# Heads' rows scaled by ScalarE instead of VectorE in the edge loop of a graph network's last layer, with the first answer moved

### What does this kernel compute?

```python
def _agg(entity_emb, relation_emb, head, tail, relation_type):
    head_emb, tail_emb = entity_emb[head], entity_emb[tail]
    rel_emb = relation_emb[relation_type]
    ricci = _l2_normalize(tail_emb + rel_emb)
    hyper_head = expmap0(head_emb)
    hyper_tail = expmap(tail_emb, hyper_head)
    hyper_rel = expmap(rel_emb, hyper_head)
    res = project(mobius_add(hyper_tail, hyper_rel))
    res = jax.nn.relu(logmap(res, hyper_head) + ricci * 1e-07)
    sums = jnp.zeros(...).at[head].add(res)
    counts = jnp.zeros(...).at[head].add(1.0)
    return sums / jnp.clip(counts, 1.0, None)[:, None]
```

### Which lines change?

ScalarE multiplies heads' rows by `kA`, tile by tile, for all quarters but the last four of each hop; for those VectorE does it as before. `kA` lies in SBUF instead of PSUM. VectorE's first addition no longer waits for the tails by a semaphore of their own, since ScalarE scales a quarter's heads after its tails. ScalarE gives its first answer of a step ahead of the scaling of heads and kinds of the fourth quarter, where the kinds of that quarter came ahead of the answer before.

```diff
-    kB, kC = (two(n, [P, M], F32) for n in ("coef_b", "coef_c"))
+    kA, kB, kC = (two(n, [P, M], F32) for n in ("coef_a", "coef_b", "coef_c"))
...
-    names, kA = near_dve[:, 0:BN], [near_dve[:, BN + s * M:BN + (s + 1) * M] for s in range(2)]
+    names = near_dve[:, 0:BN]
...
+        def scale_heads(u):
+            s, t = turn(u)
+            for k in range(t.start, t.stop):
+                h = pr[s][:, k, 0:D]
+                a.activation(h, h, ACT.Copy, scale=kA[s][:, k:k + 1]).then_inc(heads_scaled, 1)
...
             if not first:
                 scale_tails(p)
+                scale_heads(p)
                 scale_kinds(p)
                 scale_tails(p + 1)
+                scale_heads(p + 1)
                 scale_kinds(p + 1)
                 scale_tails(p + 2)
                 scale_tails(p + 3)
                 relu(p)
+                scale_heads(p + 2)
                 scale_kinds(p + 2)
                 relu(p + 1)
+            answer(j, 0)
+            if not first:
+                scale_heads(p + 3)
                 scale_kinds(p + 3)
-            answer(j, 0)
...
-            tt_(p_, p_, kA[s][:, t].unsqueeze(2).to_broadcast([P, GQ, D]), MUL)
-            v.wait_ge(tails_scaled, (u + 1) * GQ)
-            v.wait_ge(l.sem, l.done())
+            if u < QUARTERS - QN:
+                v.wait_ge(heads_scaled, (u + 1) * GQ)
+            else:
+                tt_(p_, p_, kA[s][:, t].unsqueeze(2).to_broadcast([P, GQ, D]), MUL)
+                v.wait_ge(tails_scaled, (u + 1) * GQ)
+                v.wait_ge(l.sem, l.done())
             tt_(out, out, p_, ADD)
```

More of the change, by code:

```diff
@@ L2133, in edge_loop3 @@
     near_dve = st.enter_context(nc.psum_tensor(fresh("beside3"), [P, 512], F32))
-    names, kA = near_dve[:, 0:BN], [near_dve[:, BN + s * M:BN + (s + 1) * M] for s in range(2)]
+    names = near_dve[:, 0:BN]
     got = [st.gather_sem(fresh(f"got3{r}")) for r in range(TAILS)]
     keyed = [st.sem(fresh(f"keyed{r}")) for r in range(HOTS)]
-    squared, rooted, kinds_last, mixed = sem("squared"), sem("rooted"), sem("kinds_last"), sem("mixed3")
+    squared, rooted, kinds_last, heads_scaled, mixed = sem("squared"), sem("rooted"), sem("kinds_last"), sem("heads_scaled"), sem("mixed3")
     (shaped, cleared, near_made, near_full, near_taken, coefs, tails_scaled, kinds_scaled, summed, positive, sum_made, added, asked, answered) = (
```

### Where does the old version spend its time?

One profiled execution on the slowest core, in us unless ns is written; L12 is line 12 of the kernel. 1 busy time (PEld: TensorE's weight loads), 2 busy tenths in 40 slices (PEclk: granted clock), 3 DMA queues, 4 the chain that ended last, 5 costly groups with the idle time before them and its releaser, 6 DMA issues. The chain is left out here.

```text
span 5626.7 us, 75910 instructions
## 1 busy us (share of the span) xinstructions
PE 2921.6 (52%) x18016; PEld 2319.4 (41%) x18017; DVE 3694.6 (66%) x6551; ACT 1758.5 (31%) x5177; POOL 3448.3 (61%) x3376
## 2 busy tenths in 40 slices
PE   4444578725555554363655344646463345555553
PEld 1233456524445444252443234545353234444443
DVE  6445554227777776134143578999898579999987
ACT  0155500001111111100010145565654155555563
POOL 4677145367777775351721577777771677777770
PEclk7655599856666666585867656655555565555555
DMA  3821050047777776400000222222220222222210
GB/s 76 204 79 53 0 144 2 2 127 218 220 217 214 216 219 172 164 9 4 1 7 9 59 52 48 54 46 54 46 46 19 62 50 46 54 46 54 50 38 12
DMA packets 477270, 448.75 MB, mean 80 GB/s; under 512 B 119530, under 2 KB 424109, under 8 KB 476604
## 3 DMA queue, kind: packets, MB, share of 16 engines
q1 hardware_dynamic: 236938, 229.64, 14.5%
q0 software_dynamic: 116768, 136.51, 10.6%
q10 hardware_dynamic: 123282, 79.08, 5.1%
HBM read 307.81 MB, written 137.16 MB: 79 GB/s over the span
## 5 line engine op out<-in xcount | busy, mean ns | idle before, releaser
L2193 POOL DMA_INDIRECT tg<-tab_d,tail_ids x1632 | 1708.5, 1047 | 533.6 <-issue 494.7
L446 POOL DMA_INDIRECT sorted_edges_d<-place_batch x784 | 813.2, 1037 | 863.0 <-DMA place_batch<-place_queue_d 353.7
L2232 PE MATMUL acc<-msg,sum_hot 128*96 128x65 f32 x3264 | 547.0, 366 | 967.6 <-ACT msg L2306 755.7
L2232 PEld LDWEIGHTS acc<-msg,sum_hot 128*96 128x96 f32 x3264 | 529.4, 279 | 983.7 <-issue 983.7
L1522 POOL DMA_INDIRECT xg<-tab_d,src_i x784 | 770.6, 983 | 252.7 <-issue 238.2
L2222 PE MATMUL hr<-near_table,near_hot 128*128 x4896 | 682.2, 270 | 184.2 <-issue 87.0
L2222 PEld LDWEIGHTS hr<-near_table,near_hot 128*128 128x128 f16 x4896 | 500.0, 106 | 367.8 <-issue 270.1
L2281 ACT ACTIVATE pr<-hr 128x396 f32<-128x396 f32 x576 | 277.3, 482 | 595.0 <-PE hr L2222 586.0
L2295 ACT ACTIVATE msg<-tg,coef_b 128x64 f32<-128x64 f32 x1632 | 396.6, 334 | 31.2 <-DVEq L2706 31.2
L1536 PE MATMUL hq<-ex,sameU 128*128 128x128 f32 x1568 | 271.4, 352 | 258.6 <-DVEq L1641 189.9
L1536 PEld LDWEIGHTS hq<-ex,sameU 128*128 128x128 f32 x1568 | 264.5, 267 | 273.7 <-issue 273.5
(11 more groups left out here) (484 smaller groups left out, 5359.5 us busy)
## 6 DMA issues: line engine op xcount, KB each, us to landing
ex<-spread_d SPq DMA_DIRECT2D x112, 448.0 KB, 5.5
msg_d<-back ACTq DMA_DIRECT2D x112, 448.0 KB
near_hot<-head_row_d SPq DMA_DIRECT2D x96, 408.0 KB
tg<-tab_d,tail_ids POOLq DMA_INDIRECT x1632, 2.5
spread_d<-zeros ACTq DMA_DIRECT2D x28, 896.0 KB
spread_d<-zeros SPq DMA_DIRECT2D x28, 896.0 KB
idsU<-dst_short_d SPq DMA_DIRECT2D x112, 224.0 KB, 6.5
pairs_d<-pair_m SPq DMA_DIRECT2D x3, 4800.0 KB
```

Source lines behind the costliest of these rows:

```text
L446: l.eng.indirect_dma_start(K.sorted_edges[:, :], bass.IndirectOffsetOnAxis(ap=K.batch[:, n % 2, 0, k:k + 1], axis=0), K.batch[:, n % 2, 1, ...
L2193: e.indirect_dma_start(tg[:, u % TAILS * GQ + k, :], None, K.tab3, bass.IndirectOffsetOnAxis(ap=K.tail_ids[:, u * GQ + k:u * GQ + k + 1], ...
L2232: ins = e.matmul(sums[:, bass.ds(at[k], D + 1)], sum_hot[u % 2][:, k, :], msg[u % QN][:, k, :], start=False, stop=False, skip_group_check= ...
```

### What were the times without the change?

| | us |
|---|---|
| median of 3 runs | 5628.24 (5626.79 to 5635.65) |
| the profiled execution, its own time | 5628.49 |
| its span | 5626.7 |
| VectorE busy in the span | 3694.6 (66%) |
| GpSimd busy | 3448.3 (61%) |
| ScalarE busy | 1758.5 (31%) |
| TensorE matmuls busy | 2921.6 (52%) |

### What did the forecast say?

The prediction took GpSimd's row gathers, 91.9 us a step, to bound the steady steps. 5628.2 less 11 us in the hops' last steps gave 5617, rounded to 5619 us for ScalarE delay; 8 times in 10 between 5606 and 5646.

### Faster or slower?

Run time went up by 1.2%.

| | before | after |
|---|---|---|
| median | 5627.51 us (6 runs, 5624.99 to 5635.65) | 5696.9 us (6 runs, 5691.77 to 5707.57) |
| span of the profiled execution | 5626.7 us | 5702.9 us |

The change makes the kernel slower: the ratio of the times is 1.0124 (95% interval 1.0111 to 1.0137), 69 us.

What follows compares the result with a forecast made beforehand.

Steps and rivals of the forecast that it cites:

- The bound: Last layer's steady steps: GpSimd's row gathers bind at 91.9 us a step; ScalarE, 57% busy, has room.
- The rival's estimate: ScalarE's own order becomes the loop: 91 us a step against GpSimd's 91.9; slower by over 0.2% given 0.22.
- The middle term: In TensorE: three near quarters at 7.1 us, less a head start, an add of 5.7, a fourth: 32.5 us.
- The price of the loop: If a step took 93.5 us instead, 22 steps lose 1.6 us each, 35 us, less the 11: 5652 us.
- The gain: Last step of each hop, after the last gather: four VectorE multiplies saved, 5.6 us, twice 11.1 us.
- worth nothing: In the steady steps VectorE's freed time only becomes a longer wait for gathered rows, so it gains nothing.

### Why was the prediction wrong?

**Outcome.** 5619 us was forecast (5606 to 5646), 5696.9 us measured. The main cause: ScalarE's 68 added scalings of a step, 16.6 us, stand between a step's coefficients and the next step's first eviction (ScalarE's copy of fetched rows out of PSUM). They stand in a loop of three engines: coefficients, ScalarE's scalings, TensorE's fetches with ScalarE's evictions, ScalarE's answers, VectorE's next coefficients. Pauses of ScalarE, 8.2 us of them before, took in about half of that work; the stretch from coefficients to first eviction grew from 44.6 to 52.35 us. The loop now takes 97.0 us a step where the gathers need 92, and nine steps in each of two hops lost 87.6 us by the trace. Three changes to the kernel after bear this out. With the scalings left out on ScalarE and not put back on VectorE it took 5602.55 us, against 5635.98 for the kernel before on that chip. With the scalings of the third and fourth quarter's heads given back to VectorE it took 5618.16 us there. With all the scalings kept and only the fourth quarter's 34 (heads and kinds) spread between the evictions, it took 5642.05 us, though ScalarE was as busy.

**The bound (the step that failed).** The prediction held that GpSimd's gathers bind every steady step and that ScalarE, 57% busy, has room. The first half was right of the kernel before: with VectorE's multiply alone left out, the steps stayed at 92 us (92.8 to 91.8 in the second hop) and VectorE's wait for gathered rows grew from 24.5 to 43.0 us in 600. The second half was wrong. ScalarE had time free but not at that place; it ended at 72% busy and was late all the same, and VectorE waited for its second and third answers 7.0 and 5.7 us a step.

**The rival's estimate.** The prediction did name this loop and put it at 91 us, just below the 91.9 us of the gathers, and so left it out of the sum. The same three terms, measured in one step of the trace of after:

| term | estimate | measured |
|---|---|---|
| ScalarE, coefficients to first eviction | 53.6 us | 52.35 us |
| first eviction to the third answer's start | 32.5 us | 40.8 us |
| last answers and coefficients | 5 us | 3.9 us |
| loop | 91 us | 97.0 us |

The middle term was mis-sized. It summed TensorE's matmuls (7.1 us for a near quarter, which fetches a quarter's heads' and kinds' rows, and 5.7 for an add of a quarter's messages) and left out what TensorE spends ahead of them waiting for its own issue: 1.55 and 1.79 us before two near quarters and 4.23 us before the add, 7.6 us of the 8.3 that are missing. The pause before the add, 4.25 us, stood in the trace of before too, in brackets, in the very row that the 5.7 us was read from. There the profile puts it down to VectorE's one-hot, which ended at the same moment; in after the same pause is put down to issue.

**The price of the loop.** If the loop did bind, the prediction had 22 steps lose 1.6 us each. It was 18 steady steps at 4.9 us (87.6/18), less 20 us in the two last steps: eight multiplies fewer (11.1 us), and 8.8 us of waiting for gathered rows that were there by then, since GpSimd had run ahead.

**The gain.** 11.1 us was forecast, all in the last steps. Leaving the multiply out of the kernel before measured 5601.35 against 5633.66 us, 32 us. By two traces of these kernels, the last steps gave 4.9 us, not the 11.1, for part of the freed time became a longer wait for gathered rows there too (4.9 to 8.8 us in the first hop, 5.0 to 7.5 in the second). The first steps gave 7.2 us and the steady ones 18.0, which "worth nothing" had denied. How much of the 18.0 is the change's stays open, for two traces of the unchanged kernel differ by 10.6 us in the same steps; why the first steps gained was not looked into. A gather in the stretch from 4400 to 5600 us took 1053 ns on average in the one trace and 1039 ns in the other, and 68 times 14 ns is 1 us a step; but the other trace of the kernel before had 1045 ns, and that VectorE touching SBUF less plays a part was not tested.

**The moved answer** was given no term. That was right of the steady steps: with the answer put back the kernel took 5703.59 us, 1.0118 times the kernel before against 1.0124, and a step 97.0 us. It was not quite right of the last steps, which took 84.5 us with the answer put back and 79.6 without, some 4.8 us each that the totals do not resolve.

The Trainium skill, "Perfetto Trace Analysis", section "Optimizing Scalar/DVE Operations", says that where VectorE is saturated, moving some of its work to ScalarE may make sense. The trace bears out only the "may" and the "some": at 92% busy VectorE was not what bound, moving the multiply of all four quarters of a step cost 1.2%, and moving that of two gained 0.35% (0.22 to 0.47).

The Trainium skill, "ScalarE: Activation LUTs", section "What ACT_TABLE_LOAD costs", gives 186 ns plus 93 for each per-partition pointer operand plus 0.833 ns an element, and an overlap of 93 ns between neighbours. For 64 elements and one pointer that makes, as an estimate from these figures, 332 ns, and one every 239 ns. The rows agree: 334 ns each, and 17 in 4.15 us. By the same figures most of a 64-element scaling is fixed cost. The trace shows as much: one ReLU over a quarter's 1088 elements took ScalarE 1.09 us, 17 scalings over as many elements 4.15 us. So 88 VectorE operations of 1.28 us (113 us) became 1496 ScalarE operations that raised its busy time by 344 us.

### What carries over to other kernels?

An engine's busy share says whether there is room, not where. Before work is moved to an engine that is half idle, follow the loop that goes through the new place (here coefficients to evictions to answers to coefficients), add every wait and issue pause in it from the timeline, and compare the sum with the present period. Where two bounds lie within a few per cent of each other, such a sum with an error of 6 us decides nothing; give the rival a larger chance, or move only part of the work.

Work that must go to such an engine belongs where it already waits for another: with 34 of the scalings between evictions instead of ahead of them, most of the loss was won back (5642.05 us, 0.1% above the kernel before, where it had been 1.2%).

### What did the runs show of the hardware?

TensorE's pauses with nothing to wait for were regular, in before, after and the kernel that moved half alike: 1.5 to 2.0 us ahead of a near quarter that follows a near quarter, 4.2 to 4.35 us ahead of an add that follows a near quarter, and 1.4 us ahead of an add right behind another. A near quarter behind an add started without such a pause. The program has TensorE load 17 addresses of the quarter ahead of each. That the loads are what takes the time was not tested.

An indirect gather took 0.94 us at the least and 952 or 953 ns in the median in before and after alike; the mean of 1031 to 1053 ns comes from single ones of up to 2.05 us in before and 2.79 us in after.
